# One Q/K projection for all heads, parts placed by 0/1 matrices, and a new order of work in a fused attention and FFN layer

### What is the reference?

```python
# per core: x [512, 128], 16 heads of 8
xn = layernorm(x)
q, k, v = xn @ Wq.T, xn @ Wk.T, xn @ Wv.T
score = where(causal, q @ k.T / sqrt(8), -inf)     # per head, 512 x 512
x = x + softmax(score) @ v  @ Wo.T
z = fp4(layernorm(x))                              # blocks of 16: scale, nearest of 0,.5,1,1.5,2,3,4,6
h = silu(z @ fp4(w_gate).T) * (z @ fp4(w_up).T)    # 352 wide
out = x + fp4(h) @ fp4(w_down).T
```

### What does the change do?

Q and K of a half of the sequence are each projected once (`PQ`, 128 rows, 256 columns). ScalarE copies the high part (`HI`), VectorE writes high part and rest (`LW`) to `qk`, and `RP4` places both into the stacked layout by 0/1 matrices `spreads`, four head groups at a time, each on its own 32 rows; GpSimd builds these matrices at the start (`PL`). Block 3 keeps the bank of its `OP`, which already holds x plus the attention output, and `DN.3` adds to it; for the other blocks these two products are a step `DA`, which may be placed ahead of `DN`. The scores of block 0 and the transposed ones of block 1, and six of eight parts of those of block 2, are in steps of two row groups. `SI` waits for the gate product alone. The order of all engines' steps, and the banks, are new: block 0 goes first instead of block 1. Fillers of width 256 go from 110 to 63. The lists of the other engines, the bank table and the declarations are left out here.

```diff
 ORDER = {
     "pe":
-        "B.9.512 XT0.0 PR.0.0.1 PR.0.1.1 PR.0.1.0 XT0.1 RE.0.0.1 V.0 RE.0.1.1 PR.0.0.0 RE.0.1.0 S4.1.2 RE.0.0.0 V.1 "
-        "PR.1.0.0 PR.1.1.0 PR.1.1.1 PR.1.0.1 RE.1.0.0 S4.1.0 RE.1.1.0 T.1.1 RE.1.1.1 RE.1.0.1 B.5.256 E.1.1.2 S4.3.0 "
-        "E.1.0.2 T.1.0 B.3.256 E4.1.0 S4.2.0 PV.1.2 WT.1 PV.1.3 S4.2.1 PV.1.1 PV.1.0 WT.0 OT.1 S4.0.0 B.1.256 ONT.1 "
-        "WT.2 T.2.0 B.1.256 S4.2.3 B.1.256 E4.2.1 OP.1 T.0.0 B.2.256 S4.0.2 E.0.1.0 B.2.256 E.0.0.0 B.2.256 E4.2.0 "
-        "B.1.256 S4.2.2 PV.0.1 PV.0.0 T.0.1 B.2.256 S4.3.3 XT.1 B.1.256 E.0.0.2 G.1 U.1 T.2.1 E.0.1.2 B.5.256 E4.2.2 "
-        "PV.0.3 PV.0.2 PV.2.0 PV.2.1 E4.2.3 OT.0 PV.2.2 S4.3.1 PV.2.3 ONT.0 B.2.256 HT.1 S4.3.2 DN.1 T.3.0 OP.0 OT.2 "
-        "E4.3.1 B.2.256 T.3.1 B.6.256 ONT.2 B.1.256 E4.3.3 E4.3.2 OP.2 PV.3.1 B.1.256 XT.0 PV.3.3 B.2.256 E4.3.0 G.0 "
-        "U.0 PV.3.2 B.3.256 XT.2 PV.3.0 G.2 U.2 OT.3 B.7.256 ONT.3 B.8.256 OP.3 B.15.256 HT.0 B.3.256 DN.0 XT.3 "
-        "B.1.256 G.3 U.3 HT.2 B.6.256 DN.2 B.22.256 HT.3 B.5.256 DN.3 ",
+        "B.9.512 XT0.0 PQ.0.1 PQ.0.0 XT0.1 V.0 PQ.1.0 PQ.1.1 V.1 RP4.0 RP4.1 S.0.0.0 B.1.256 S.0.0.2 S.0.1.2 B.9.256 "
+        "S.0.1.0 B.2.256 S4.2.0 WT.2 T.0.0 B.4.256 E.0.0.0 S4.2.1 S4.1.2 T.0.1 B.1.256 WT.1 E.0.1.0 B.2.256 E.0.1.2 "
+        "S4.3.1 B.1.256 T.2.0 E.0.0.2 B.1.256 E.2.0.1 B.1.256 S4.1.0 PV.0.2 T.1.1 PV.0.3 E.2.1.0 WT.0 E.1.0.2 S4.2.2 "
+        "T.1.0 PV.0.0 PV.0.1 E.1.1.2 OT.0 OA.0 S4.3.2 ONT.0 E.1.0.0 B.1.256 OP.0 E.2.1.1 PV.1.3 S4.2.3 B.2.256 E.1.1.0 "
+        "B.1.256 PV.1.2 E.2.0.0 B.1.256 S4.3.3 PV.1.0 T.2.1 PV.1.1 B.1.256 E.2.0.2 E4.2.3 OT.1 B.5.256 E.2.1.2 B.2.256 "
+        "S4.3.0 XT.0 PV.2.3 T.3.1 ONT.1 PV.2.1 E4.3.2 G.0 U.0 T.3.0 OA.1 OP.1 PV.2.0 PV.2.2 E4.3.0 OT.2 PV.3.2 ONT.2 "
+        "E4.3.1 OA.2 OP.2 PV.3.0 XT.1 E4.3.3 G.1 U.1 DA.0 PV.3.1 PV.3.3 HT.0 XT.2 OT.3 OA.3 G.2 ONT.3 U.2 OP.3 DN.0 "
+        "DA.1 B.16.256 HT.1 B.1.256 DN.1 XT.3 DA.2 G.3 U.3 HT.2 DN.2 B.10.256 HT.3 B.1.256 DN.3 ",
...
-                return chain[at[0]], done("y_centred", *at)
+                return chain[at[0]], done("y_drained" if at[0] in KEPT else "y_centred", *at)
...
-        def stack(f, side, gp):
-            b, = banks("PR", f, side, gp)
-            return stk[:, side, 2 * gp:2 * gp + 2, HS * f:HS * (f + 1)], ps[:, b, :].rearrange("p (g n) -> p g n", g=2)
+        def stack(f, g):
+            b, = banks("RP", f, g)
+            return stk[:, :, g, HS * f:HS * (f + 1)], ps[:, b, :].rearrange("p (s n) -> p s n", s=SIDES)
...
+                elif name == "PL":
+
+                    side, part = at
+                    pool.wait_ge(spreads_zeroed, 1)
+                    pool.wait_ge(same_set, 1)
+                    to = spreads[:, side, part, :].rearrange("p (a s t d) -> p a s t d", s=2, t=2, d=DH)
+                    to = to[:, :, part, :, :] if side == 0 else to[:, :, :, part, :]
+                    nc.gpsimd.tensor_copy(to, same[:, :].rearrange("p (a d) -> p a d", d=DH).unsqueeze(2).to_broadcast([P, G, 2, DH])).then_inc(spreads_set, 1)
...
-                if name == "WX":
-                    side, = at
-                    act.wait_ge(wqk_loaded, 16)
-                    drain(*fourfold(side)).then_inc(w4_ready[side], 1)
-                elif name == "XD0":
+                if name == "XD0":
                     f, = at
                     b, = banks("XT0", f)
                     act.wait_ge(xnT_turned, number("pe", "XT0", f))
                     drain(xnT[:, HS * f:HS * (f + 1)], ps[:, b, 0:HS]).then_inc(xnT_ready, 1)
                 elif name == "HI":
-                    f, side, gp = at
-                    b, = banks("PR", *at)
-                    act.wait_ge(projected, number("pe", "PR", *at))
-                    drain(high[:, f, side, 2 * gp:2 * gp + 2, :], ps[:, b, :].rearrange("p (g n) -> p g n", g=2)).then_inc(high_ready, 1)
+                    f, side = at
+                    b, = banks("PQ", *at)
+                    act.wait_ge(projected, number("pe", "PQ", *at))
+                    drain(qk[:, 0, f, side, :], ps[:, b, 0:HS]).then_inc(high_ready, 1)
                 elif name == "LO":
-                    act.wait_ge(split, number("pe", "RE", *at))
+                    act.wait_ge(placed, placings(*at))
...
-                    act.wait_ge(chain[i], done("up", i))
+                    act.wait_ge(chain[i], done("gate", i))
...
+                elif name == "LW":
+                    f, side = at
+                    b, = banks("PQ", *at)
+                    dve.wait_ge(high_ready, number("act", "HI", *at))
+                    nc.vector.tensor_tensor(qk[:, 1, f, side, :], ps[:, b, 0:HS], qk[:, 0, f, side, :], ALU.subtract).then_inc(rest_ready, 1)
                 elif name == "LO":
-                    dve.wait_ge(split, number("pe", "RE", *at))
+                    dve.wait_ge(placed, placings(*at))
...
-                elif name == "PR":
-                    f, side, gp = at
+                elif name == "PQ":
+                    f, side = at
                     b, = banks(name, *at)
                     claim(pe, name, *at)
-                    pe.wait_ge(w4_ready[side], 1)
+                    pe.wait_ge(wqk_loaded, 16)
                     pe.wait_ge(xnT_ready, number("act", "XD0", f))
-                    for gl in range(2):
-                        g = 2 * gp + gl
-                        last = nc.tensor.matmul(ps[:, b, HS * gl:HS * (gl + 1)], w4[:, side, g, :], xnT[:, HS * f:HS * (f + 1)],
-                                                start=(gl == 0), stop=False, skip_group_check=True)
-                    last.then_inc(projected, 1)
-                elif name == "RE":
-                    f, side, gp = at
-                    b, = banks("PR", *at)
-                    pe.wait_ge(less_high_set, SIDES)
-                    pe.wait_ge(high_ready, number("act", "HI", *at))
-                    nc.tensor.matmul(ps[:, b, :], less_high[:, side, :], high[:, f, side, 2 * gp:2 * gp + 2, :].rearrange("p g n -> p (g n)"),
-                                     start=False, stop=True, skip_group_check=True).then_inc(split, 1)
+                    nc.tensor.matmul(ps[:, b, 0:HS], wa[:, side, :], xnT[:, HS * f:HS * (f + 1)], start=True, stop=True).then_inc(projected, 1)
+                elif name in ("RP", "RP4"):
+                    f = at[0]
+                    groups = [(g, *banks("RP", f, g)) for g in (range(NG) if name == "RP4" else (2 * at[1], 2 * at[1] + 1))]
+                    for g, _ in groups:
+                        claim(pe, "RP", f, g)
+                    pe.wait_ge(spreads_set, 2 * SIDES)
+                    pe.wait_ge(rest_ready, max(number("dve", "LW", f, side) for side in range(SIDES)))
+                    for side in range(SIDES):
+                        for part in range(2):
+                            for g, b in groups:
+                                last = nc.tensor.matmul(ps[:, b, HS * side:HS * (side + 1)], spreads[VW * g:VW * (g + 1), side, part, :],
+                                                        qk[VW * g:VW * (g + 1), part, f, side, :],
+                                                        start=(side == 0 and part == 0), stop=(part == 1), skip_group_check=True)
+                                if side and part:
+                                    last.then_inc(placed, 1)
...
+                elif name == "OA":
+                    i, = at
+                    b, = banks("OP", i)
+                    claim(pe, "OP", *at)
+                    pe.wait_ge(x_loaded[i // HT_TILES], 16)
+                    nc.tensor.matmul(ps[:, b, 0:D], ident[:, :], xs[:, i, :], start=True, stop=False, skip_group_check=True)
                 elif name == "OP":
                     i, = at
                     b, = banks(name, i)
-                    claim(pe, name, *at)
-                    pe.wait_ge(x_loaded[i // HT_TILES], 16)
-                    nc.tensor.matmul(ps[:, b, 0:D], ident[:, :], xs[:, i, :], start=True, stop=False)
                     pe.wait_ge(chain[i], done("on_drained", i))
-                    nc.tensor.matmul(ps[:, b, 0:D], onT[:, i, :], wa[:, 3, :], start=False, stop=True).then_inc(chain[i], 1)
+                    nc.tensor.matmul(ps[:, b, 0:D], onT[:, i, :], wa[:, 3, :], start=False, stop=True, skip_group_check=True).then_inc(chain[i], 1)
...
+                elif name == "DA":
+                    i, = at
+                    b, = banks("DN", i)
+                    claim(pe, "DN", i)
+                    pe.wait_ge(chain[i], done("on_drained", i))
+                    nc.tensor.matmul(ps[:, b, 0:D], ident[:, :], xs[:, i, :], start=True, stop=False, skip_group_check=True)
+                    nc.tensor.matmul(ps[:, b, 0:D], onT[:, i, :], wa[:, 3, :], start=False, stop=False, skip_group_check=True)
                 elif name == "DN":
                     i, = at
-                    b, = banks(name, i)
-                    claim(pe, name, *at)
```

(97 more changed lines are left out.)

### Where does the old version spend its time?

How to read it: one execution, slowest core, us unless ns; L and a number is a source line. 1 busy time by engine, 2 the same in 40 slices (tenths; PEclk the granted TensorE clock), 3 DMA queues, 4 the chain that set the end, 5 groups by cost and what they waited for, 6 DMA issues and landing times.

```text
span 99.4 us, 2534 instructions; the slowest of 8 cores (96.4 to 99.4 us)
## 1 busy us (share of the span) xinstructions
PE 85.7 (86%) x992; PEld 62.6 (63%) x992; DVE 60.2 (61%) x138; ACT 45.8 (46%) x84; POOL 33.6 (34%) x80
## 2 busy tenths in 40 slices
PE   0867999969999999999969989999999768768970
PEld 0326868636676667676649758878766557647960
DVE  5657359395907487866965158963517569959400
ACT  7613585564547043547344543289575611231011
POOL 7441063118863711352103811335351275000000
PEclk9999999999755899999999999999999999999999
DMA  1770000000000000000000000000000000000000
GB/s 46 165 226 11 0 0 0 0 7 0 0 0 0 7 0 0 0 13 0 0 0 7 3 7 0 26 7 0 7 0 0 0 0 7 0 26 0 26 0 26
DMA packets 1563, 1.53 MB, mean 15 GB/s; under 512 B 144, under 2 KB 1424, under 8 KB 1552
## 3 DMA queue, kind: packets, MB, share of 16 engines
q1 hardware_dynamic: 1552, 1.38, 5.3%
HBM read 1.11 MB, written 0.26 MB: 14 GB/s over the span
## 4 chain that ended last, share of the span: by engine, by line
PE 79%; DVE 6%; ACT 5%; DMA 4%; issue 2%; SPq 1%
PE ps L766 15%; PE ps L869 11%; PE ps L699 9%; PE ps L784 7%; PE ps L733 6%; PE ps L907 5%; PE ps L741 5%; PE ps L720 5%; DMA xs<-x 4%; PE ps L926 3%; ACT pt L550 2%; DVE negmax L647 2%; PE ps L792 1%; PE ps L936 1%; PE ps L879 1%
## 5 line engine op out<-in xcount | busy, mean ns | idle before, releaser
L647 DVE TENSOR_REDUCE negmax<-ps 128x2 f32<-128x1024 f32 (+3 forms) x24 | 24.3, 1043 | 11.5 <-PE ps L720 11.4
L766 PE MATMUL ps<-identb 128*128 128x256 bf16 (+1 forms) x119 | 20.0, 297 | 9.7 <-POOL maskt L467 2.8
L550 ACT ACTIVATE pt<-ps 128x1024 f32<-128x1024 f32 (+2 forms) x24 | 20.6, 881 | 14.4 <-PE ps L741 14.4
L766 PEld LDWEIGHTS ps<-identb 128*128 128x128 bf16 x119 | 10.5, 100 | 16.4 <-POOL maskt L467 2.8
L869 PE MATMUL ps<-pt,vaug 128*32 128x128 f32 x320 | 11.9, 290 | 0.1
L869 PEld LDWEIGHTS ps<-pt,vaug 128*32 128x32 f32 x320 | 8.5, 114 | 2.8 <-issue 1.8
L784 PE MATMUL ps<-xnT,w 128*128 128x256 f32 x32 | 7.5, 382 | 0.6 <-ACT xnT L506 0.6
L741 PEld LDWEIGHTS ps<-stk 32*128 32x128 f32 x160 | 7.7, 200 | 0.2
L741 PE MATMUL ps<-stk 32*128 32x128 f32 x160 | 7.7, 270 | 0.0
L733 PE MATMUL ps<-shT,sel 4*128 4x256 f32 (+3 forms) x64 | 7.4, 411 | 0.0
L784 PEld LDWEIGHTS ps<-xnT,w 128*128 128x128 f32 x32 | 5.9, 190 | 1.5 <-ACT xnT L506 0.8
(11 more groups left out here) (128 smaller groups left out, 140.9 us busy)
## 6 DMA issues: line engine op xcount, KB each, us to landing
wraw<-w_ffn SPq DMA_DIRECT2D x1, 576.0 KB, 5.5
xs<-x SPq DMA_DIRECT2D x2, 128.0 KB, 3.5
wa<-w_attn SPq DMA_DIRECT2D x2, 128.0 KB, 3.8
out<-ys SPq DMA_DIRECT2D x4, 64.0 KB, 1.5
```

The lines of the kernel that those rows point to most:

```text
L550: nc.scalar.activation(pt[:, slot(i, g0), 2 * ap:2 * ap + 2, 0:w], ps[:, b0:b1 + 1:b1 - b0, 0:w], ACT.Exp, scale=SCALE).then_inc(e_done, 1)
L647: nc.vector.tensor_reduce(negmax[:, i, 2 * ap:2 * ap + 2, g0:g0 + n], ps[:, b0:b1 + 1:b1 - b0, 0:n * w].rearrange("p b (n w) -> p b n w", ...
L766: nc.tensor.matmul(dst, identb[:, :], identb[:, :].unsqueeze(1).to_broadcast([P, width // P, P]), start=first, stop=True, skip_group_check ...
```

### How long did it take before?

| | |
|---|---|
| time, median of 3 runs | 101.51 us (101.45 to 102.28) |
| profiled execution | 101.22 us |
| span of the core shown (6), the slowest | 99.4 us; others 96.4 to 98.8 |
| granted TensorE clock, mean of span | 0.966 on core 6, 1.0 on the others |
| busy: PE, DVE, ACT, POOL | 86%, 61%, 46%, 34% |
| chain that ended last: PE, DVE, ACT | 79%, 6%, 5% |
| filler matmuls of width 256 | 110, in all 16.6 us busy (they overlap their neighbours) |
| on the chain: one subtraction `RE` (line 792) | 0.23 us, eight of them |
| on the chain: x and attention output added in `DN.3` (lines 921, 922) | 0.22 and 0.22 us |

### What was predicted before the run?

TensorE was taken to bound the kernel from first projection to last PV, then block 3's chain. Terms -4 + 2 - 2.4 - 1 = -5.4 us, partly taken back for VectorE, gave 96.8 us, range 93.5 to 100.0.

### What happened to the run time?

Run time went down by 10.3%.

| | before | after |
|---|---|---|
| time, median | 101.9 us (101.45 to 104.27) | 91.65 us (90.37 to 91.96) |
| ratio | | 0.8966, 95% interval 0.8832 to 0.91 |
| profiled execution, span of its slowest core | 101.22 us, 99.4 us | 91.6 us, 89.8 us |
| spans of the eight cores | 96.4 to 99.4 us | 87.8 to 89.8 us |
| granted clock, lowest of the cores | 0.966 | 0.991 |

The page of after, slowest core (3): span, granted clock in 40 slices, chain that ended last.

The account below looks back on a forecast made before the run.

Parts of the forecast that it names:

- the projection: Head, one projection per side and half: TensorE spared about 5 us, of which 4 us were counted as gain.
- the tail: Behind the last PV: fewer fillers and products ahead of the down product, 2.4 us gained, plus 1 us from moved work.
- the middle: Steps split into two row groups at half the rate: 3 us lost, 1 us won by fewer fillers.
- taken back for VectorE: Part of the summed 5.4 us gain given back because VectorE has the same reductions in less time.
- The placing: Head: 32 added matmuls of 32 rows and 256 columns on four row groups, put at 1.9 us of TensorE.
- The first scores: Head: the first score hardly comes earlier, since copy, subtraction, placing and drain follow each other.
- The danger: Fewer fillers drop TensorE's clock for ten more microseconds: 5 us given back, ending near 103 us; slower had chance 0.07.

### Why was the prediction wrong in size, though right in direction?

The main cause of the 10.2 us is that TensorE has less to do on the path, 4.2 us by the projection and 3.3 us in the tail, waits less in between, and keeps its full clock all the while. Two steps of the prediction failed: the middle, forecast at 2 us lost (3 us for steps on two row groups less 1 us for fewer fillers), was 1.0 us won; and the clock that the slowest core had been losing before, worth some 1.7 us, was left out of the sum. PV are the matmuls that multiply with V; the last one ends TensorE's dense stretch. Three parts were measured on cores whose clock stayed at 1.0; the fourth is what the time, that of the slowest core, fell beyond them:

| part | forecast | measured |
|---|---|---|
| one projection, parts placed | -4 | -4.2 (92.3 to 88.1 us of span, when the old projection is put back) |
| order, pair steps, fillers up to the last PV | +2 | -1.0 (last PV from 73.2 to 72.2 us with the old projection) |
| behind the last PV | -3.4 | -3.3 (23.4 to 20.1 us) |
| taken back for VectorE | +0.7 | not measured by itself; the other parts leave nothing for it |
| lost clock of the slowest core | not counted | -1.7 (10.2 less 8.5) |

**The projection was sized rightly.** The forecast was that TensorE is spared about 5 us and 4 us reach the end. With the old projection put back in the changed kernel, and the clock held, the time was 96.23 us against 91.65, and an undisturbed core ended 4.2 us later. TensorE's busy time up to the last PV was 67.7 us there and 63.0 us in the changed kernel, which has six fillers (0.7 us) more: some 5.3 us spared. The placing had been put at 1.9 us where its own figures give 1.8; it changes nothing. The first scores indeed came no earlier (13.1 us against 12.7 us on an undisturbed core). Per side and half of the sequence one product took the place of four, and 32 placing matmuls run on four row groups at once: the trace has 16 of them in 0.75 us.

**The tail was read rightly.** The old last 22 fillers ended at 94.4 us with the quantised h there at 93.1; now h is there at 85.3 us and its transposes start at 85.5. Behind them one filler stands instead of five fillers and two products. Expected were 3.4 us, and what follows the last PV is 3.3 us shorter. The kernel before with the new projection took 23.3 us from the last PV to its end, and 19.9 us once it had the new tail as well, on a core that kept its clock there: these 3.4 us need no new order of blocks.

**The middle had the wrong sign.** The forecast counted 3 us lost to steps of two row groups and 1 us won by fewer fillers. The loss is real and larger: two pair steps took 1.74 us where one step of four took 0.98, and by such readings all six cost about 4.2 us. But steps were priced one by one, and what else the new order does to TensorE's list of work was not. With the old projection in the new order TensorE was busy only 1.2 us longer up to the last PV (66.4 to 67.7 us), since 14 fillers fewer stand there (about 1.6 us, an estimate at 0.11 us each) and the transposes and down product of one more block now come behind the last PV. And it was idle 2.2 us less (3.8 to 1.5 us). The old stream waited 0.95 us for reductions and copies ahead of its first transposed scores, since it began with block 1, whose first reductions take 1.22 us each, while block 0's take 0.69; in the new order the longest wait behind the projection is 0.71 us, and the four waits of 0.22 to 0.78 us for ScalarE that the old stream had further on are gone. So the last PV began 1.0 us earlier, not 2 us later. That makes 3 us of the miss. No run took these moves apart, so the share of each is an estimate.

**The slowest core was left out of the sum.** The page of before showed a granted clock of 0.60 from 25 to 30 us on the slowest core, and the prediction used it only as a danger. It was a cost already paid: in 12 of 14 further executions of the kernel before at least one core had a mean clock of about 0.95, and such a core ended at 99.9 to 102.4 us instead of about 96.6. The two executions without one took 100.43 and 100.27 us, against medians of 102.14 and 102.19 us: 1.7 and 1.9 us. In the changed kernel's four executions the lowest mean clock of a core is 0.991. The 1.7 us by which the time fell more than the span of untouched cores fit this; the size is a difference, and no run gave the kernel before its clock back alone.

Windows of the slowest core of before show it: busy us of PE first, the granted clock after POOL.

```profile
20.00:25.90 5.90, 4.92 (x47) 3.29 (x47) 4.75 (x6) 3.18 (x7) 3.18 (x5) 1.00 0.01 3
26.00:32.00 6.00, 6.00 (x66) 3.91 (x68) 2.97 (x4) 3.51 (x6) 3.60 (x5) 0.50 0.00 0
33.00:90.00 57.00, 51.81 (x739) 38.78 (x737) 37.53 (x90) 26.62 (x50) 18.47 (x42) 1.00 0.02 5
```

**The danger was named rightly and priced far too low.** The way to the other side was a clock that falls with fewer fillers, for 5 us and a time near 103 us. It did not happen, because the remaining fillers stand where TensorE would wait: the changed kernel without the 16 of its head (1.8 us of work) took 114.03 us instead of 91.65. The new projection alone in the old order let TensorE wait 1.96 us, lost the clock for 17.1 us on every core of the profiled execution and took 103.43 us; with 22 fillers in its waits and one drain earlier it took 97.62 us. So the projection alone, unfilled, would have gained nothing (ratio to before 1.0221, interval 1.0048 to 1.0394).

The Trainium skill, "TensorE: Matmul & The Clock Gate", section on the HAM clock gate, has two levels of the clock and says that activity releases the lower one. The two levels agree with every window here that lies wholly at one of them (0.50 and 1.00). The release does not always: in the kernel without head fillers, core 1 was recorded busy 20.00 of 20.00 us from 20 to 40 us and again from 40 to 60 us and stayed at 0.50; the measurement decides.

### What carries over to other kernels?

In this kernel, bound by TensorE, less TensorE work paid only once the waits that the shorter stream uncovered were filled (103.43 against 97.62 us). So look at the granted clock of all cores before and after each part, since one part alone can come out slower for its lost clock and tell nothing of its worth. Price an order of work by its steps and by the waits that it ends; here the waits were 2.2 us. And where the time is that of the slowest core, ask what only that core pays; here a core with a lost clock was in 12 of 14 executions.

### What did the hardware show that was not expected?

A lost clock can stay lost for long although TensorE is busy: after waits of some tenths of a microsecond between 14 and 17 us, seven cores of the changed kernel without head fillers stayed at 0.5 for 20 to 58 us, and one for 6.8 us, in the same execution of the same program. Why the cores differ stays open.

A second delay is at the start, where the windows show a granted clock of 1.0. The eight projection matmuls of after on core 2 and, in the second fence, on core 3 (ns: min, median, max; first and last start us):

```profile
L799 PE MATMUL ps<-xnT,wa x8: 379/379/454, 8.1 to 10.8; 128*128 128x256 f32 x8
```

```profile
L799 PE MATMUL ps<-xnT,wa x8: 379/631/763, 8.1 to 12.4; 128*128 128x256 f32 x8
```

Core 3's ran partly at half the rate until about 12 us, and it ended at 89.8 us against 88.1 us. The 1.0 shown there is no measurement: the trace's own clock records begin, with the full clock, at 12.2 us on core 3 and 11.6 us on core 1 (which ended at 89.5 us), but at 5.8 to 8.0 us on the other six (87.8 to 88.5 us), and the time ahead of the first record is counted as 1.0. With the durations, this says that cores 1 and 3 got their full clock some 4 to 6 us later. Core 0 before is the same case: its first record is at 11.7 us, its first twelve projection matmuls took 4.43 us where those of core 3 took 2.83, and it ended at 98.8 us. This delay is in the time of both kernels. Why it strikes some cores and not others stays open.
